# Four block sums of each later batch made by GpSimd in its own loop

## The edit

The four sums of batches 1 to 7 leave VectorE's queue for a loop on GpSimd, in the order s3, s1, s2, s4. The sums of batch 0 stay on VectorE. ScalarE's copy of product 1 gets a wait for u2 of the batch before.

```diff
+            def sums(b):
+                pool.wait_ge(x_in, 16 * (b + 1))
+                pool.wait_ge(p7_mm, b)
+                g.tensor_tensor(s_whole[:, 2, :, :], x_block(x_raw, 0, 0), x_block(x_raw, 0, 1),
+                                ALU.subtract).then_inc(s3_made, 1)
+                pool.wait_ge(p5_mm, b)
+                pool.wait_ge(p6_mm, b)
+                g.tensor_tensor(s_whole[:, 0, :, :], x_block(x_raw, 0, 1), x_block(x_raw, 1, 1),
+                                ALU.add).then_inc(s1_made, 1)
+                pool.wait_ge(s1_made, b + 1)
+                g.tensor_tensor(s_whole[:, 1, :, :], s_whole[:, 0, :, :], x_block(x_raw, 0, 0),
+                                ALU.subtract).then_inc(s2_made, 1)
+                pool.wait_ge(s2_made, b + 1)
+                pool.wait_ge(s4_lo, b)
+                g.tensor_tensor(s4_whole[:].rearrange("p (t s) -> p t s", t=KT), x_block(x_raw, 1, 0),
+                                s_whole[:, 1, :, :], ALU.subtract).then_inc(s4_made, 1)
+
+            with pool.Fori(0, NB - 1) as r:
+                sums(r + 1)
...
             def copy_p1(b):
                 act.wait_ge(p1_mm, b + 1)
                 if not first(b):
+                    act.wait_ge(u2_made, b)
                     act.wait_ge(y11_done, b)
...
             make_u2(0)
-            sum_s12(1)
-            sum_s4(1)
             make_u3(0)
...
             low_s12(1)
-            sum_s3(1)
             make_y21(0)
...
                 make_u2(b)
                 make_u3(b)
-                if more:
-                    sum_s3(b + 1)
                 low_p(b)
...
                 make_y22(b)
-                if more:
-                    sum_s12(b + 1)
-                    sum_s4(b + 1)
                 make_y11(b)
```

More of the change, by code:

```diff
@@ L1057, in low_x, with sum_s12, sum_s3, sum_s4 @@
                                 x_hi[:, rows, :].bitcast(f32), ALU.subtract).then_inc(xk_lo[kh], 1)
[L1059 to L1064, removed]
+            def sum_s12():
+                dve.wait_ge(x_in, 16)
                 v.tensor_tensor(s_whole[:, 0, :, :], x_block(x_raw, 0, 1), x_block(x_raw, 1, 1),
                                 ALU.add).then_inc(s1_made, 1)
-                dve.wait_ge(s1_made, b + 1)
+                dve.wait_ge(s1_made, 1)
                 v.tensor_tensor(s_whole[:, 1, :, :], s_whole[:, 0, :, :], x_block(x_raw, 0, 0),
                                 ALU.subtract).then_inc(s2_made, 1)
[L1071 to L1074, removed]
+            def sum_s3():
                 v.tensor_tensor(s_whole[:, 2, :, :], x_block(x_raw, 0, 0), x_block(x_raw, 0, 1),
                                 ALU.subtract).then_inc(s3_made, 1)
-            def sum_s4(b):
-                dve.wait_ge(s2_made, b + 1)
+            def sum_s4():
+                dve.wait_ge(s2_made, 1)
                 v.tensor_tensor(s4_whole[:].rearrange("p (t s) -> p t s", t=KT), x_block(x_raw, 1, 0),
@@ L1164, in _ @@
             weff_wait(dve, LAST)
-            sum_s12(0)
+            sum_s12()
             low_x(0, 0)
-            sum_s4(0)
+            sum_s4()
             low_s12(0)
@@ L1181, in _ @@
             low_u(0)
-            sum_s3(0)
+            sum_s3()
             for bank in range(4):
```

## The computation

```python
wg = (weight + lora_delta).reshape(O, I // GROUP, GROUP)
idx = jnp.searchsorted(thresholds, wg / scale, side='left')
...
w_eff = w_q + lora_delta                    # layer 0
x = x + x @ w_eff.T
...
base_out = jnp.einsum('bsi,io->bso', x, W)  # layer 1
xr = jnp.einsum('bsi,bir->bsr', x, lora_A[adapter_indices])
x = x + base_out + jnp.einsum('bsr,bro->bso', xr, lora_B[adapter_indices]) * SCALING
```

## Baseline

| what | value |
|---|---|
| time, median of 3 (lowest to highest) | 329.11 us (328.77 to 329.73) |
| the profiled execution's own time | 329.35 us |
| its span in the trace | 327.2 us |
| TensorE matmul (PE) busy | 301.0 us, 92% |
| VectorE (DVE) busy | 261.9 us, 80% |
| ScalarE (ACT) busy | 169.8 us, 52% |
| GpSimd (POOL) busy | 108.3 us, 33% |
| mean granted TensorE clock | 0.99 of full speed |

### Profiler output for the unedited kernel

One profiled execution on the slowest core, in us unless ns is written; L12 is line 12 of the kernel. 1 busy time (PEld: TensorE's weight loads), 2 busy tenths in 40 slices (PEclk: granted clock), 3 DMA queues, 4 the chain that ended last, 5 costly groups with the idle time before them and its releaser, 6 DMA issues.

```text
span 327.2 us, 4541 instructions
## 1 busy us (share of the span) xinstructions
PE 301.0 (92%) x1402; PEld 247.3 (76%) x1402; DVE 261.9 (80%) x431; ACT 169.8 (52%) x273; POOL 108.3 (33%) x101
## 2 busy tenths in 40 slices
PE   1495799799999999799999999999999999999995
PEld 1384588588888878588878788888888888888884
DVE  6999999999999999999995956838839559468341
ACT  2898987977998892568042433223413332233100
POOL 0699999479599946700000000000000000000000
PEclk9999799799999999999999999999999999999999
DMA  6964100110014000050217072180360620811102
GB/s 179 366 219 159 47 33 0 65 35 32 32 35 130 31 2 0 0 187 7 64 65 251 8 251 70 64 240 16 122 198 0 223 97 4 280 37 64 66 32 97
DMA packets 13330, 31.17 MB, mean 95 GB/s; under 512 B 2306, under 2 KB 7682, under 8 KB 12290
## 3 DMA queue, kind: packets, MB, share of 16 engines
q1 hardware_dynamic: 13314, 30.98, 28.3%
HBM read 22.58 MB, written 8.39 MB: 95 GB/s over the span
## 4 chain that ended last, share of the span: by engine, by line
PE 71%; POOL 11%; DVE 7%; issue 4%; DMA 2%; ACT 2%; POOLq 1%; SPq 0%; ACTq 0%; DVEq 0%
PE acc L1417 10%; PE acc L1418 10%; PE acc L1416 10%; PE acc L1323 4%; PE q_ps L1416 4%; PE acc L1332 4%; PE q_ps L1418 4%; PE q_ps L1417 4%; PE ps_u L1403 4%; PE acc L1341 4%; POOL w_lo L490 3%; DVE q_ps L967 2%; PE acc L1422 2%; DMA x_raw<-xT 2%; PE acc L1302 2%
## 5 line engine op out<-in xcount | busy, mean ns | idle before, releaser
L967 DVE SCALAR_TENSOR_TENSOR q_ps<-mask,dcb,q_ps 128x512 f32<-128x512 uint8 x96 | 71.6, 746 | 1.7 <-ACT mask L636 0.5
L636 ACT ACTIVATE mask<-norm,negbrk 128x512 uint8<-128x512 f32 x96 | 61.5, 714 | 4.8 <-POOL norm L514 2.7
L1323 PE MATMUL acc<-w_hi,weff_hi 128*128 128x512 f32 x104 | 28.6, 413 | 2.9 <-ACT b_raw L652 2.0
L523 POOL TENSOR_TENSOR weff_lo<-quan,weff_hi 128x256 fp32r<-128x256 f32 x32 | 24.4, 784 | 16.8 <-ACT weff_hi L645 16.8
L1332 PE MATMUL acc<-w_lo,weff_hi 128*128 128x512 f32 x104 | 28.3, 418 | 0.0
L1341 PE MATMUL acc<-w_hi,weff_lo 128*128 128x512 f32 x104 | 26.9, 401 | 1.4 <-POOL weff_lo L523 1.4
L773 ACT ACTIVATE s_hi<-s_whole 128x512 fp32r<-128x512 f32 x8 | 5.0, 631 | 42.1 <-DVE s_whole L1075 42.1
L769 ACT ACTIVATE s_hi<-s_whole 128x1024 fp32r<-128x1024 f32 x8 | 8.5, 1060 | 33.1 <-DVE s_whole L1068 33.1
L1323 PEld LDWEIGHTS acc<-w_hi,weff_hi 128*128 128x128 f32 x104 | 19.0, 192 | 8.6 <-ACT b_raw L652 2.5
L1417 PE MATMUL acc<-t_lo,s_hi 128*128 128x512 f32 x64 | 25.4, 397 | 0.0
L1418 PE MATMUL acc<-t_hi,s_lo 128*128 128x512 f32 x64 | 25.2, 394 | 0.0
(11 more groups left out here) (171 smaller groups left out, 821.4 us busy)
## 6 DMA issues: line engine op xcount, KB each, us to landing
x_raw<-xT SPq DMA_DIRECT2D x8, 1024.0 KB, 5.7
y_out<-y SPq DMA_DIRECT2D x14, 512.0 KB, 2.8
stage<-w SPq DMA_DIRECT2D x8, 512.0 KB, 6.2
b_raw<-lora_b SPq DMA_DIRECT2D x64, 64.0 KB, 2.2
wraw<-weight SPq DMA_DIRECT2D x14, 256.0 KB, 2.9
y_out<-y SPq DMA_DIRECT2D x4, 256.0 KB, 2.0
stage<-weight SPq DMA_DIRECT2D x2, 256.0 KB, 6.8
stage<-lora_a SPq DMA_DIRECT2D x8, 64.0 KB, 2.7
```

Of the source, the lines that this page charges most:

```text
L523: g.tensor_tensor(weff_lo[:, k % 3, t, :], quan[:, k % 3, row_tile(t)], weff_hi[:, k % 3, t, :].bitcast(f32), ALU.subtract).then_inc(weff_ ...
L636: a.activation(mask[:, k % 2, i, :], norm[:, k % NN, :], ACT.Sign, bias=negbrk[:, i + 1:i + 2]).then_inc(mask_ready, 1)
L967: v.scalar_tensor_tensor(out=bank, in0=mask[:, k % 2, n - 1, :], scalar=dcb[:, n:n + 1], in1=bank, op0=ALU.mult, op1=ALU.add).then_inc(sel ...
L1323: t_.matmul(acc[2 * i + h][:], weff_hi[:, k % 3, t, i * P:(i + 1) * P], w_hi[:, j * OP + t, h * HB:(h + 1) * HB], start=first and t == 0, ...
```

## Expected

TensorE was taken to bound the kernel from the second batch on. A 1.6 us loss at product 6 and a 0.6 us wait becoming about 0.7 us made about 1.7 us, once: 330.8 us, range 329.8 to 331.9.

## Timing with the edit

Change in run time: +0.95%.

The changed kernel takes 333.06 us (median of 15 runs, 330.77 to 336.40) against 329.60 us before (15 runs, 328.38 to 330.74). The ratio is 1.0095, interval 1.0067 to 1.0122: slower, by about 3.1 us. The ratio leaves out two of the changed kernel's 15 runs, 335.88 and 336.40 us, as over 1.5% above its fastest one, so it gives less than the 3.5 us between the medians. The profiled execution took 331.61 us.

A forecast was written before the change was run, and what follows sets the result against it.

The forecast's parts named there:

- No gain from a lighter VectorE: Steady loop: TensorE bounds, VectorE has slack, so taking four sums of some 0.7 us each off it shortens nothing; faster 0.04.
- The first term: Passage from batch 0 to 1: GpSimd's sums delay y21, product 6 of batch 1 starts late, TensorE loses 1.6 us.
- the 1.05 us or 1.6 us: GpSimd's time per sum: 1.05 us would give 329.9 us (within 0.3%, chance 0.24); 1.6 us would give 332 us.
- The second term: Batch 1's correction product: x load slips 1.1 us, third sum takes 0.6 us longer; 0.6 us wait reappears at 0.7 us.

## Looking back

### Why the prediction was wrong

The forecast was slower by 1.7 us, 330.8 us with a range to 331.9. The direction and the place were right; the time came out at 333.06 us, 1.0095 of before (1.0067 to 1.0122). Of the 2.3 us between them 0.5 us is the base: the forecast stood on 329.11 us for the kernel before, which took 329.60 us beside the changed one. The rest lies in one term of its sum, the second one below.

- **Main cause.** The loss is made once, in the passage from batch 0 to batch 1, in two waits of TensorE: 1.70 us ahead of product 6 of batch 1, one of the seven block products that make up a batch, and 3.02 us ahead of lora_22, the matmul that adds the adapter's correction in batch 1, where the kernel before waited 0.60 us. The first comes from the four sums of batch 1, which GpSimd starts only when product 7 of batch 0 is done; the second from the next load of x, which came later and took longer. With these four sums back on VectorE, and those of batches 2 to 7 left on GpSimd, the kernel took 329.51 us, 1.0007 of before. With these alone on GpSimd it took 331.04 us. With GpSimd making all of them, but the third, which alone needs product 7, last for batch 1, it took 328.23 us, and product 6 did not wait. So the first wait comes from the place of one wait at the head of an in-order queue, more than from the 1.29 us that a sum takes there.
- **No gain from a lighter VectorE: right.** VectorE lost 16.3 us of work and TensorE still worked all of the 50 us from 200 to 250 us, as before.
- **The first term, 1.6 us at product 6: right.** The sums took 1.29 to 1.30 us each, not the 1.05 us or 1.6 us that were held possible. The fourth ended 5.3 us after product 7 had released the first, VectorE's low parts and y21, a block of the output, followed, and product 6 of batch 1 waited 1.70 us, where it had waited for nothing.
- **The second term, a wait at lora_22 that stays near 0.7 us: wrong, and this is the step that failed.** It had the load of x for batch 2 slip by 1.1 us, and it did, measured from the start of product 4 of batch 0 (171.37 - 162.09 = 9.28 us, against 171.91 - 163.75 = 8.16 us before). But it took the load's own time as fixed. The load took 8.50 us to land instead of 6.22 us, and lora_22 waited 3.02 us. That is 2.4 us more than the 0.60 us of before, where 0.1 us had been forecast; with the load's 2.28 us added, the forecast's own 0.7 us becomes about 3.0 us. With ScalarE's rounding of the adapter's product put ahead of the sum that needs this load, that wait was gone and the kernel took 328.40 us.
- **What went with the longer load.** The load was issued 1.78 us after the first store of y instead of 2.32 us. It overwrites the x of batch 1 and so waits for VectorE's low part of that x, which needs ScalarE's high part. Before, VectorE made the third sum just ahead of y21, ScalarE rounded it and only then x, whose high part began at 169.53 us, and the low part had to wait for it and began at 170.61 us. In the changed kernel the third sum is made first, the high part of x began at 167.77 us, and the low part began at 170.08 us without a wait. All six profiles with 1.78 or 1.79 us show a load of 7.4 to 8.6 us, both with 2.32 us show 6.2 or 6.3 us. In the trace of the changed kernel the last four of the load's 128 packets follow one another 0.31 us apart, the last starting 5.64 us after the first (4.53 us before). Such a tail looks like one late DMA engine that holds up the whole load, but no view tells the engines apart. The Trainium skill, on the page "DMA: Bandwidth & Descriptors", section "Why a DMA increments its semaphore by 16 and not by 1", says that the engines of one transfer finish independently and that only the full count means that all data has landed. The trace shows only the landing, 8.50 us after the issue and behind those last packets. That the store still in flight is what delays the load was not tried, so the cause of the longer load stays open.
- **The sum.** 1.70 + 3.02 - 0.60 = 4.12 us in the profiled run, where the rest of the kernel from the passage on is 4.16 us longer; over all runs about 3.1 us. The wait at lora_22 varies with the load: 2.02 us in another run of the same kernel, whose load took 7.5 us. Without TensorE's waits that rest of the kernel takes 162.5 to 162.9 us in six profiles, of the kernel before, the changed one and four variants, so the waits account for the loss there whatever the medians say.
- **The clock, which the forecast left out.** A mean granted clock of 0.985 or less showed in 11 of 21 runs of the changed kernel and in 7 of 46 of the one before, timed beside it or its variants. In one profile the granted clock was 0.91 from 184 to 200 us, behind the two waits. But the loss is there without it: at a mean clock of 0.998 or more four runs of the changed kernel took 330.77 to 331.61 us and six of the one before 328.06 to 328.95 us, 3.0 us apart in the median. With the waits filled by matmuls that nothing reads, low clocks came in 2 of 10 runs, but the kernel still took 332.88 us. So the waits themselves make the loss; how much the lower clock adds to the median is not settled.
- **Open.** Two variants, the third sum last and the adapter's rounding first, came out 0.4% and 0.5% faster than the kernel before although each still had a wait of TensorE in its profile. So the medians do not divide the loss between the two waits; only the traces do. In the profile of the second 1.39 us lie ahead of the passage, where TensorE does the same work; the one profile of the first, its slowest run, shows no such gain. The start of the passage varies by over a microsecond between profiles (162.4 to 163.8 us where the granted clock had been 0.90 from 33 to 66 us), and the traces give no cause for that.

### What to carry to other kernels

When work moves to an idle engine's queue, look at the first trip of its loop as well as at the steady one: the steady order (third sum first) was free here, and the same order cost some 3 us at the one passage where products come in another order. Put what can start early first in such a queue, and look for what stands behind a wait on it that doesn't need it, as the adapter's rounding behind a sum of the next batch did. A transfer's time to land is no constant: when a change moves its issue toward another transfer, give that term a range of its own.

### What the runs showed of the hardware

- GpSimd and VectorE held each other up where both worked on operands in SBUF. In the changed kernel a low part of x took 2.31 us on VectorE beside a sum on GpSimd, against 1.22 us alone; that sum took 1.62 us instead of 1.30 us:

```profile
183.94 1.62 POOL L628 TENSOR_TENSOR s_whole<-x_raw,s_whole 128x512 f32<-128x512 f32 x1
...
184.33 2.31 DVE L1078 TENSOR_TENSOR x_lo<-x_raw,x_hi 128x1024 fp32r<-128x1024 f32 x1
```

  The Trainium skill, on the page "SBUF — State Buffer", section "SBUF: two separate sides", says that the port pair the two engines share is locked for a whole instruction, so that the loser blocks. These rows agree: the low part ended 1.08 us after that sum (186.64 against 185.56 us), near the 1.22 us that it takes alone. It cost no time, as TensorE was busy through it.
- A load of 1 MB landed in 6.2 or 6.3 us in two profiles and in 7.4 to 8.6 us in six. What goes with it in all eight is that the slower ones were issued 0.54 us sooner after a store of y; that this is the cause was not tried.
- TensorE's granted clock fell behind waits of 1.70 and 2.02 us in one run, and stayed at 1.00 behind waits of 1.70 and 3.02 us in another.
